# A fused attention-and-FFN block: row mean and deviation of the second layer norm by two matmul columns, ScalarE's square root and VectorE's reciprocal

## The chip, the cores and the metric

The kernel runs on one core of one Trainium2 chip, as a single launch. The metric is the device time of that launch in microseconds (us). A core has five engines that run side by side and wait for each other by semaphores: TensorE (PE, with its weight loads as PEld), VectorE (DVE), ScalarE (ACT), GpSimd (POOL) and SyncE (SP). Each engine takes its own instructions strictly in the order in which they are written; an instruction whose semaphore is not there yet holds up all that stands behind it on that engine.

## What is computed

The input is `x`, 1024 rows (4 x 256) of 256 numbers. Cut to what matters, the reference is:

```
x = x + tanh(g_xattn) * expert_mlp(layernorm(x), token_ids)      # one of 4 experts for each row
n = layernorm(x)                                                 # the second layer norm
base   = n @ W_base.T + b_base
logits = n @ router_W.T                                          # 8 router logits, the largest is taken
h      = (n @ A.T) kept for that expert alone                    # 8 experts x rank 16
x = x + tanh(g_ffn) * (base + 2 * h @ Bw)
layernorm(x) = (x - mean(x)) / sqrt(var(x) + 1e-5)
```

The change concerns the mean and the deviation of the second layer norm.

## The kernel before

The rows are sorted by expert into T = 8 tiles of 128 rows. A first half of the program routes tokens, gathers the rows and loads and turns the weights. Then come NP = 11 passes of the expert MLP: the eight tiles, and three extra passes for tiles in which two experts meet. The last pass (pass 10) belongs to the last tile. The result after the first residual is called x1 and stands in `xs`.

The second half treats each tile t so. TensorE turns x1 of the tile (`turn_x1`, line 630). ScalarE copies the turned tile out of PSUM, rounded (`x1_upper`, helper line 496, tile `x1T_hi`), and VectorE takes the rest (`x1_lower`, helper line 943, tile `x1T_lo`). `ffn_product` (line 734) is six matmuls of 392 columns: 256 of the base product, 128 of the LoRA's first product, 8 router logits. The weights have been centred, so the product needs no mean of x1; it needs only the factor rstd2 = 1/sqrt(var + eps) at the very end. VectorE finds the largest logit (`top_logit`, line 970), its index (`top_expert`, line 978) and keeps that expert's 16 columns (`keep_expert`, line 985, tile `hm`). TensorE turns `hm` (line 674), ScalarE and VectorE split it into `hmT_hi` and `hmT_lo` (the same helper lines 496 and 943), and `delta_product` (line 741) adds three matmuls to the tile's product. VectorE then forms the result (`residual2`, line 992: product times rstd2 plus `res`, where GpSimd has put x1 plus bias ahead of time, line 416), and GpSimd stores the rows by an indirect DMA (`store`, line 424).

The statistics stand beside that. ScalarE reads x1 twice for each tile (`stats2`): line 535 sums the row for the mean, line 538 squares the centred row and sums it. Each sum costs an ACTIVATE and a read of the accumulator. VectorE makes the variance (`variance2`, line 974, one column), and GpSimd raises two tiles' variances to the power -0.5 (`rstd_second`, line 420), between its stores; the stores run STORES_BEHIND = 2 tiles behind.

All engines run one loop by hand, `ITERATIONS` (i = 0 to 21). With j = i - 11, iteration i of an engine holds the pieces of pass i, i - 1 and i - 2 while there are passes, and of tiles j + 1, j - 1, j - 2 and j - 3. So the table of calls in each engine's loop is the order of the work. Around the seam of the two halves ScalarE's loop reads: `aT_hi` of pass 9, `lora_b_hi` (line 480), `aT_hi` of pass 10, `x1_upper(0)`, `x1_upper(1)`. TensorE's reads: `turn_x1(1)`, then `turn_x1(2)`, which waits for `x1T_lo` of tile 0 because it writes the same PSUM bank, then the second product of pass 10, then `ffn_product(0)`. ScalarE's function tables are loaded once, by hand, at the program's start (`preload_act_table_set`, line 440).

The order of VectorE in one iteration of the second half is this:

```
if a_tile(j - 1):
    variance2(j - 1); top_logit(j - 1)
...
if a_tile(j - 1):
    top_expert(j - 1)
if a_tile(j - 3):
    residual2(j - 3)
if a_tile(j - 2):
    hm_lower(j - 2)
if a_tile(j - 1):
    keep_expert(j - 1)
if j >= 1 and a_tile(j + 1):
    x1_lower(j + 1)
```

Of the kernel before, what the change touches and what calls it, by code (L numbers as in the profile page):

```python
# [16 lines left out]
ALU = mybir.AluOpType  # L17
ACT = mybir.ActivationFunctionType
AX_X = mybir.AxisListType.X
F32 = mybir.dt.float32  # L20
# [5 lines left out]
P = 128  # L26
# [8 lines left out]
def build_block(nc, x, token_ids, ctx_w, g_xattn, g_ffn, w_base, b_base, router_w, lora_a, lora_b, out):  # L35
# [7 lines left out]
    T = N // P  # L43
    C = N // P
    FW = D + GR + G
    TILE_SHIFT = P.bit_length() - 1
    assert E == 4 and D == 2 * P and GR == P and ctx_w.shape[1:] == (D, D) and w_base.shape == (D, D)

# [12 lines left out]
    RSTD_LATER = [(3, 5), (5, 8)]  # L61

    FFN_WEIGHTS_AT = 8
    STORES_BEHIND = 2

    WARM = {"start": 6, "ctx": 4, "x0": 2, "h0": 2}
    LOWER_ON_PE = range(2, 6)
# [8 lines left out]
    def passes_before_ffn(t):  # L76

        return max(EXTRAS_END, PASSES.index(("main", t)) + 1)
# [5 lines left out]
    with ExitStack() as stack:  # L84
        def sb(name, shape, dt=F32):
            return stack.enter_context(nc.sbuf_tensor(name, shape, dt))
# [4 lines left out]
        def sem(name):  # L91
            return stack.enter_context(nc.semaphore(name))
# [51 lines left out]
        ffn_nat = sb("ffn_nat", [P, 4, D])  # L144
        ffn_neg_mean = sb("ffn_neg_mean", [P, 4])
        ffn_ctr = sb("ffn_ctr", [P, 4, D])
        ffn_hi = sb("ffn_hi", [P, KC, FW], F32R)
        ffn_lo = sb("ffn_lo", [P, KC, FW], F32R)
        lora_b_nat = sb("lora_b_nat", [P, KC, GR])
        lora_b_ctr = sb("lora_b_ctr", [P, KC, GR])  # L150
        lora_b_hi = sb("lora_b_hi", [P, D], F32R)
# [16 lines left out]
        stat_out = sb("stat_out", [P, D])  # L168
        neg_mean2 = sb("neg_mean2", [P, T])
        sumsq2 = sb("sumsq2", [P, T])  # L170
        var2 = sb("var2", [P, T])
        rstd2 = sb("rstd2", [P, T])
        top8 = sb("top8", [P, 2, 8])
        top_index = sb("top_index", [P, 2, 8], U32)
# [97 lines left out]
        x1T_hi_done = sem("x1T_hi_done")  # L272
        x1T_lo_done = sem("x1T_lo_done")
        mean2_done = sem("mean2_done")
        sumsq2_done = sem("sumsq2_done")
        var2_done = sem("var2_done")
        rstd2_done = sem("rstd2_done")
        ffn_done = sem("ffn_done")
        top_done = sem("top_done")
# [5 lines left out]
        delta_done = sem("delta_done")  # L285
        result_done = sem("result_done")

        CONSTS = 17 + E - 1

        def passes(hi, lo, w_hi, w_lo):  # L290

# [6 lines left out]
        def column(v, n):  # L298
            return v[:, n:n + 1]
# [8 lines left out]
        def a_pass(p):  # L308
            return 0 <= p < NP

        def a_tile(t):
            return 0 <= t < T
# [18 lines left out]
        def _(pool):  # L331
# [11 lines left out]
                               pattern=[[-1, P]], channel_multiplier=1).then_inc(consts_pool, 1)  # L343
            pool.memset(ident[:], 0.0).then_inc(consts_pool, 1)
            pool.memset(minus_half[:], -0.5).then_inc(consts_pool, 1)

            def iota(out, pattern, per_partition):
                pool.iota(out, pattern, base=0, channel_multiplier=per_partition,
# [3 lines left out]
            iota(iota_slot[:], [[1, P]], 0)  # L352
            iota(token[:, :, 0], [[0, C]], C)
            iota(token[:, :, 1], [[1, C]], 0)
            pool.wait_ge(consts_pool, 7 + E - 1)
            pool.affine_select(out=ident[:], in_=ident[:], compare_op=ALU.not_equal, fill=1.0, base=0,
                               pattern=[[-1, P]], channel_multiplier=1).then_inc(consts_pool, 1)
            iota(iota_part[:], [[0, 1]], 1)
# [56 lines left out]
                pool.wait_ge(x1_done, passes_before_ffn(t))  # L415
                pool.tensor_tensor(res[:, t], xs[:, t], bias[:], ALU.add).then_inc(biased, 1)  # L416

            def rstd_second(t):
                pool.wait_ge(var2_done, t + 2)
                pool.tensor_tensor(rstd2[:, t:t + 2], var2[:, t:t + 2], minus_half[:, 0:2], ALU.pow).then_inc(rstd2_done, 2)  # L420

            def store(t):
                pool.wait_ge(result_done, t + 1)
                pool.indirect_dma_start(out_rows, bass.IndirectOffsetOnAxis(column(row_of, t), 0),  # L424
                                        res[:, t, :], None).then_inc(rows_out, 16)
# [1 line left out]
            for t in range(T):  # L427
                add_bias(t)
            for t in range(T):
                if t >= STORES_BEHIND:  # L430
                    store(t - STORES_BEHIND)
                if t % 2 == 0:
                    rstd_second(t)
            for t in range(T - STORES_BEHIND, T):
                store(t)
            pool.wait_ge(rows_out, 16 * T)

# [1 line left out]
        def _(sc):  # L439
# [12 lines left out]
            sc.wait_ge(consts_pool, CONSTS)  # L452
            sc.activation(neg_ident[:], ident[:], ACT.Copy, scale=-1.0).then_inc(neg_ident_done, 1)
            sc.activation(ident_r[:], ident[:], ACT.Copy).then_inc(ident_r_done, 1)
            sc.wait_ge(gates_in, 32)
            sc.activation(gates[:], gates_raw[:], ACT.Tanh).then_inc(gates_done, 1)
            ctx_upper(0)
# [15 lines left out]

            def ffn_upper(k):
                sc.wait_ge(ffn_turned, k + 1)
                sc.activation(ffn_hi[:, k], ps_ffn[0][:, 0:FW], ACT.Copy).then_inc(ffn_hi_done, 1)

            def lora_b_upper():
                sc.wait_ge(lora_b_turned, 1)
# [46 lines left out]
            def x1_upper(t):  # L526
                upper(t, ps_x1_turned[t % 2], D, two(x1T_hi, t), x1T_done, x1T_hi_done, ffn_done)

            def stats2(t):
                sc.wait_ge(x1_done, passes_before_ffn(t))  # L530
                if t == 0:
                    sc.wait_ge(ffn_mean_done, 4)
                else:
                    sc.wait_ge(sumsq2_done, t)
                sc.activation(stat_out[:], xs[:, t], ACT.Identity, scale=-1.0 / D,
                              accum_out=column(neg_mean2, t)).then_inc(mean2_done, 1)
                sc.wait_ge(mean2_done, t + 1)
                sc.activation(stat_out[:], xs[:, t], ACT.Square, bias=column(neg_mean2, t),  # L538
                              accum_out=column(sumsq2, t)).then_inc(sumsq2_done, 1)

            sc.wait_ge(extra_tile_done, 1)
            _, extra_at = nc.values_load_multi_w_load_instructions(
# [7 lines left out]
            for i in ITERATIONS:  # L550
                j = i - FFN_AT
                turned = (1,) if i == 0 else TURN_IN.get(i - 1, ())
                if i > 0:
                    for t in turned:
                        x_upper(t)
                for t in CENTRE_IN.get(i, ())[:1]:
                    if i > 0:
                        centre(t)
                if a_pass(i):
                    silu_of(i)  # L560
                if i == 0:
                    x_upper(1)
                    centre(2)
                for t in CENTRE_IN.get(i, ())[1:]:
                    centre(t)
                if a_pass(i - 1):
                    upper(i - 1, ps_aT_of(i - 1), D, two(aT_hi, i - 1), aT_done, aT_hi_done, y_done)
                for t in turned:
                    if t in LOWER_ON_PE:
                        x_lower_act(t)  # L570
                if j == 0:
                    x1_upper(0)
                    x1_upper(1)
                if a_tile(j):
                    stats2(j)
                if a_tile(j - 2):
                    hm_upper(j - 2)
                if j >= 1 and a_tile(j + 1):
                    x1_upper(j + 1)
                for e in EXTRA_COPIED_IN.get(i, ()):  # L580
                    extra_x(e)
                if i == 0:
                    ffn_mean(2)
                if i == FFN_WEIGHTS_AT - 1:
                    ffn_mean(3)
                if 0 <= i - FFN_WEIGHTS_AT < KC:
                    ffn_upper(i - FFN_WEIGHTS_AT)
                if i == FFN_WEIGHTS_AT + KC:
                    lora_b_upper()

        @block.tensor
        def _(pe):
# [126 lines left out]
            def ffn_product(t):  # L719
                pe.wait_ge(x1T_lo_done, t + 1)  # L720
                if t == 0:
                    pe.wait_ge(ffn_lo_done, KC)
                    pe.wait_ge(lora_b_lo_done, 1)
                if t == 1:
                    pe.wait_ge(x1_done, NP - 1)
                if t == 2:
                    pe.wait_ge(aT_lo_done, NP)
                if t == 3:
                    pe.wait_ge(act_done, NP)
                if t >= NB:  # L730
                    pe.wait_ge(result_done, t - NB + 1)
                for k in range(KC):
                    for m, (v, w) in enumerate(passes(x1T_hi[:, t % 2, k], x1T_lo[:, t % 2, k], ffn_hi[:, k], ffn_lo[:, k])):
                        last = pe.matmul(ps_second[t % NB][:, 0:FW], v, w, start=(k == 0 and m == 0),  # L734
                                         stop=(k == KC - 1 and m == 2), skip_group_check=True)
                last.then_inc(ffn_done, 1)

# [78 lines left out]
        def _(dve):  # L816
# [90 lines left out]

            def ffn_lower(k):
                dve.wait_ge(ffn_hi_done, k + 1)
                dve.tensor_tensor(ffn_lo[:, k], ps_ffn[0][:, 0:FW], ffn_hi[:, k].bitcast(F32), ALU.subtract).then_inc(ffn_lo_done, 1)  # L910

            def lora_b_lower():
                dve.wait_ge(lora_b_hi_done, 1)
# [55 lines left out]
                dve.wait_ge(ffn_done, t + 1)  # L969
                dve.max(top8[:, t % 2], ps_second[t % NB][:, D + GR:FW]).then_inc(top_done, 1)  # L970

            def variance2(t):
                dve.wait_ge(sumsq2_done, t + 1)
                dve.tensor_scalar(column(var2, t), column(sumsq2, t), 1.0 / D, EPS, ALU.mult, ALU.add).then_inc(var2_done, 1)

            def top_expert(t):
                dve.wait_ge(top_done, t + 1)
# [42 lines left out]
            for i in ITERATIONS:  # L1020
# [6 lines left out]
                if i == EXTRA_AT - 1:  # L1027
                    first_extra_x()
                if a_tile(j - 1):
                    variance2(j - 1)  # L1030
                    top_logit(j - 1)
                for t in MEASURE_IN.get(i, ())[:1]:
                    if i > 0:
                        measure(t)
# [7 lines left out]
                        extra_rstd(e)  # L1042
                if a_tile(j - 1):
                    top_expert(j - 1)
                if a_pass(i - 1):
                    lower(i - 1, ps_aT_of(i - 1), D, two(aT_hi, i - 1), two(aT_lo, i - 1), aT_hi_done, aT_lo_done, y_done)
                if a_tile(j - 3) and not a_pass(i - 2):
# [44 lines left out]
```

## Time and profile before

| what | us |
|---|---|
| median of 3 runs | 65.67 |
| lowest and highest of them | 65.54 and 66.4 |
| the execution that was profiled | 65.5 |
| span of its trace, first to last instruction | 63.8 |
| what lies outside that span | 1.7 (65.5 less 63.8) |

The profile is one execution of its own, and all times of rows are counted from the start of its span. A row of the timeline has the start, the duration, the engine, the line of the kernel, the operation, what is written and read, and in brackets how long the engine was idle just before and what ended that. Instructions of one engine overlap a little: the next can start before the one ahead has ended, so the distance from start to start is what an instruction costs its engine, and the duration is what a reader of its result waits for. The chain that ended last is followed back from the last instruction; "issue" in it is time for which the profile shows no other cause.

### The profile page before, as it was taken

What the parts mean: (1) busy time and instruction counts of PE and PEld (TensorE: products, weight loads), DVE (VectorE), ACT (ScalarE), POOL (GpSimd) and SP (SyncE); (2) the same over time, 40 slices, a digit from 0 to 9 for tenths busy, and PEclk for the clock granted to TensorE, in tenths of its full rate; (3) what the DMA queues carried; (4) which work ended last, traced back from release to release, by engine and by line L of the source; (5) the groups of instructions that cost most, each with busy time, mean ns of one, the idle gap of its engine ahead of it and who ended that gap; (6) DMA issues with size and microseconds to landing.
All of it is one profiled execution on the core that took longest, in us unless ns stands there. A gap on an engine that the chain in (4) does not pass through costs nothing.

```text
span 63.8 us, 1269 instructions
## 1 busy us (share of the span) xinstructions
PE 50.7 (79%) x329; PEld 40.8 (64%) x330; DVE 41.8 (66%) x162; ACT 37.8 (59%) x113; POOL 35.8 (56%) x66
## 2 busy tenths in 40 slices
PE   0999989756769999699879999899999999943000
PEld 0334852324749987597769988689999999732000
DVE  3049893379864784898473777864999999975000
ACT  5321677566998768746384555679988889220000
POOL 5902078888478945940005000699758878788600
PEclk9999999999999999999999999999999999999975
DMA  0369993534303200000000000000000222222220
GB/s 0 31 149 352 360 182 89 126 75 105 67 36 108 72 0 0 0 5 0 0 0 0 0 10 0 0 5 0 0 0 0 82 87 87 87 82 82 82 82 0
DMA packets 4951, 3.90 MB, mean 61 GB/s; under 512 B 2888, under 2 KB 4432, under 8 KB 4944
## 3 DMA queue, kind: packets, MB, share of 16 engines
q0 software_dynamic: 768, 2.10, 11.1%
q1 hardware_dynamic: 3888, 1.72, 10.7%
q8 instruction: 3, 0.05, 0.4%
q10 hardware_dynamic: 288, 0.00, 0.2%
q14 instruction: 4, 0.03, 0.2%
HBM read 2.77 MB, written 1.05 MB: 60 GB/s over the span
## 4 chain that ended last, share of the span: by engine, by line
PE 51%; ACT 10%; DVE 9%; issue 9%; POOL 8%; DMA 6%; ACTq 0%; DVEq 0%
PE ps_h L695 7%; PE ps_ffn L747 7%; PE ps_ffn L734 7%; PE ps_hmT L695 6%; DMA xs<-in_x,row_of 6%; POOL out_x L424 5%; ACT silu L521 4%; PE ps_aT L630 3%; PE ps_y L695 3%; PE ps_ffn L695 3%; DVE xs L965 2%; PE ps_x1T L630 2%; ACT xT L487 2%; PE ps_xT L734 2%; POOL xs L370 2%
## 5 line engine op out<-in xcount | busy, mean ns | idle before, releaser
L370 POOL DMA_INDIRECT xs<-in_x,row_of x8 | 7.9, 993 | 3.7 <-issue 1.9
L424 POOL DMA_INDIRECT out_x<-res,row_of x8 | 8.1, 1013 | 2.9 <-DVE res L992 1.7
L416 POOL TENSOR_TENSOR res<-xs,bias 128x256 f32<-128x256 f32 x8 | 5.6, 738 | 6.5 <-DVE xs L965 6.5
L695 PE MATMUL ps_h<-ctx_hi,xT 128*128 (+1 forms) x24 | 5.9, 307 | 1.8 <-DVE xT L1003 0.8
L747 PE MATMUL ps_ffn<-warm 128*128 128x512 bf16 x14 | 5.7, 554 | 1.6 <-DVE warm L828 1.5
L695 PEld LDWEIGHTS ps_h<-ctx_hi,xT 128*128 128x128 f32 x24 | 4.1, 188 | 3.1 <-issue 2.4
L949 DVE SCALAR_TENSOR_TENSOR act<-ps_h,rstd,silu 128x256 f32<-128x256 f32 x6 | 2.9, 483 | 3.5 <-ACT silu L521 3.5
L695 PE MATMUL ps_hmT<-ctx_hi,xT 128*128 (+1 forms) x20 | 4.9, 307 | 0.3 <-ACT xT L487 0.3
L501 ACT ACTIVATE xc<-xs,mv 128x256 f32<-128x256 f32 x8 | 4.1, 507 | 1.7 <-DVE mv L923 1.6
L390 POOL TENSOR_SCALAR ffn_ctr<-ffn_nat,ffn_neg_mean 128x256 f32<-128x256 f32 (+1 forms) x2 | 1.9, 925 | 5.5 <-ACT stat_out L471 5.5
L919 DVE BATCH_NORM_STATS2 stat<-xs 128x6 f32<-128x256 f32 x8 | 3.3, 411 | 2.2 <-DMA xs<-in_x,row_of 2.2
L521 ACT ACTIVATE silu<-ps_h,rstd 128x256 f32<-128x256 f32 x6 | 2.8, 471 | 2.9 <-PE ps_h L695 2.9
L949 DVE SCALAR_TENSOR_TENSOR act<-ps_hmT,rstd,silu 128x256 f32<-128x256 f32 x5 | 2.4, 480 | 2.9 <-ACT silu L521 2.9
L943 DVE TENSOR_TENSOR aT_lo<-ps_aT,aT_hi 128x256 fp32r<-128x256 f32 x10 | 4.1, 415 | 0.2 <-ACT aT_hi L496 0.2
L538 ACT ACTIVATE stat_out<-xs,neg_mean 128x256 f32<-128x256 f32 x8 | 4.1, 511 | 0.3
L496 ACT ACTIVATE hmT_hi<-ps_hmT 128x128 fp32r<-128x128 f32 x8 | 2.2, 275 | 3.1 <-PE ps_hmT L674 2.9
L695 PEld LDWEIGHTS ps_hmT<-ctx_hi,xT 128*128 128x128 f32 x20 | 3.4, 188 | 0.8 <-ACT xT L487 0.5
L630 PE MATMUL ps_aT<-ident,act 128*128 128x128 f32 x20 | 3.9, 274 | 0.0
L747 PEld LDWEIGHTS ps_ffn<-warm 128*128 128x128 bf16 x14 | 1.5, 121 | 3.6 <-issue 2.0
L496 ACT ACTIVATE aT_hi<-ps_aT 128x256 fp32r<-128x256 f32 x10 | 3.8, 375 | 0.0
L695 PE MATMUL ps_y<-ctx_hi,aT_hi 128*128 (+1 forms) x12 | 3.7, 309 | 0.0
L521 ACT ACTIVATE silu<-ps_hmT,rstd 128x256 f32<-128x256 f32 x5 | 2.3, 470 | 2.0 <-PE ps_hmT L695 2.0
(204 smaller groups left out, 183.6 us busy)
## 6 DMA issues: line engine op xcount, KB each, us to landing
ctx_nat<-in_ctx SPq DMA_DIRECT2D x4, 256.0 KB, 4.8
ffn_nat<-in_L_ffn_W_base SPq DMA_DIRECT2D x1, 256.0 KB
ffn_nat<-in_L_ffn_A SPq DMA_DIRECT2D x1, 128.0 KB
bias_raw<-in_L_ffn_b_base SPq DMA_DIRECT2D x1, 128.0 KB, 5.0
lora_b_nat<-in_L_ffn_Bw SPq DMA_DIRECT2D x2, 64.0 KB, 4.5
xs<-in_x,row_of POOLq DMA_INDIRECT x8, 3.2
out_x<-res,row_of POOLq DMA_INDIRECT x8
ids<-in_itok_BxS SPq DMA_DIRECT2D x1, 4.0 KB, 1.6
```

What stands on the lines that cost most here:

```text
L370: pool.indirect_dma_start(xs[:, t, :], None, x_rows, bass.IndirectOffsetOnAxis(row_of[:, t:t + 1], 0)).then_inc(rows_in[t], 16)
L416: pool.tensor_tensor(res[:, t], xs[:, t], bias[:], ALU.add).then_inc(biased, 1)
L424: pool.indirect_dma_start(out_rows, bass.IndirectOffsetOnAxis(column(row_of, t), 0), res[:, t, :], None).then_inc(rows_out, 16)
L496: sc.activation(hi, ps[:, 0:n], ACT.Copy).then_inc(done, 1)
L501: sc.activation(xc[:, t], xs[:, t], ACT.Identity, bias=mv1[:, t, 0:1], scale=-1.0).then_inc(centred, 1)
L521: sc.activation(silu[:, p % 2], ps_first[p % 2][:, 0:D], ACT.Silu, scale=column(rstd1, COL[p])).then_inc(silu_done, 1)
L538: sc.activation(stat_out[:], xs[:, t], ACT.Square, bias=column(neg_mean2, t), accum_out=column(sumsq2, t)).then_inc(sumsq2_done, 1)
L630: last = pe.transpose(ps[:, k * P:(k + 1) * P], source[:, k * P:(k + 1) * P], ident[:])
L695: last = pe.matmul(ps, v, w, start=(k == 0 and m == 0), stop=(k == KC - 1 and m == 2))
L734: last = pe.matmul(ps_second[t % NB][:, 0:FW], v, w, start=(k == 0 and m == 0), stop=(k == KC - 1 and m == 2), skip_group_check=True)
L747: pe.matmul(ps_ffn[0][:], warm[:, 0:P], warm[:], start=True, stop=True)
L949: dve.scalar_tensor_tensor(out=act[:, p % 2], in0=ps_first[p % 2][:, 0:D], scalar=column(rstd1, COL[p]), in1=silu[:, p % 2], op0=ALU.mult, ...
```

## The change

The mean of x1 no longer comes from ScalarE's sum. The FFN weights get two more columns, filled with -1/256 (the upper part) and 0 (the lower part), so that each `ffn_product` of now 394 columns leaves minus the row mean in the 393rd. VectorE copies that one column out (`copy_mean`, right behind `top_logit`). ScalarE squares as before, one iteration later than it did (`stats2(j - 1)` in place of `stats2(j)`, and behind `x1_upper`), and for each two tiles takes the square root of variance plus eps (`std2_pair`). VectorE inverts it (`invert_std`, ahead of `residual2` of the first of the two tiles). GpSimd has only the stores left. ScalarE's square root needs another set of tables, which is loaded by hand at the end of ScalarE's iteration 10.

```
-            def rstd_second(t):
-                pool.wait_ge(var2_done, t + 2)
-                pool.tensor_tensor(rstd2[:, t:t + 2], var2[:, t:t + 2], minus_half[:, 0:2], ALU.pow).then_inc(rstd2_done, 2)
...
             for t in range(T):
-                if t >= STORES_BEHIND:
-                    store(t - STORES_BEHIND)
-                if t % 2 == 0:
-                    rstd_second(t)
-            for t in range(T - STORES_BEHIND, T):
                 store(t)
...
+            pool.memset(mean_column[:], 1.0).then_inc(consts_pool, 1)
+            pool.memset(eps_column[:], EPS).then_inc(consts_pool, 1)
...
+            for k in range(KC):
+                sc.activation(ffn_hi[:, k, MEAN:FWM], mean_column[:], ACT.Copy, scale=-1.0 / D).then_inc(mean_columns_done, 1)
+                sc.activation(ffn_lo[:, k, MEAN:FWM], mean_column[:], ACT.Copy, scale=0.0).then_inc(mean_columns_done, 1)
...
             def stats2(t):
-                sc.wait_ge(x1_done, passes_before_ffn(t))
...
-                sc.activation(stat_out[:], xs[:, t], ACT.Identity, scale=-1.0 / D,
-                              accum_out=column(neg_mean2, t)).then_inc(mean2_done, 1)
                 sc.wait_ge(mean2_done, t + 1)
                 sc.activation(stat_out[:], xs[:, t], ACT.Square, bias=column(neg_mean2, t),
                               accum_out=column(sumsq2, t)).then_inc(sumsq2_done, 1)
+
+            def std2_pair(t):
+                sc.wait_ge(sumsq2_done, t + 2)
+                sc.activation(std2[:, t:t + 2], sumsq2[:, t:t + 2], ACT.Sqrt, bias=eps_column[:], scale=1.0 / D).then_inc(std2_done, 2)
...
-                if a_tile(j):
-                    stats2(j)
                 if a_tile(j - 2):
                     hm_upper(j - 2)
                 if j >= 1 and a_tile(j + 1):
                     x1_upper(j + 1)
+                if a_tile(j - 1):
+                    stats2(j - 1)
+                    if j % 2 == 0:
+                        std2_pair(j - 2)
...
+                if i == NP - 1:
+                    sc.preload_act_table_set("sqrt_and_others")
...
-                        last = pe.matmul(ps_second[t % NB][:, 0:FW], v, w, start=(k == 0 and m == 0),
+                        last = pe.matmul(ps_second[t % NB][:, 0:FWM], v, w, start=(k == 0 and m == 0),
...
-            def variance2(t):
-                dve.wait_ge(sumsq2_done, t + 1)
-                dve.tensor_scalar(column(var2, t), column(sumsq2, t), 1.0 / D, EPS, ALU.mult, ALU.add).then_inc(var2_done, 1)
+            def copy_mean(t):
+                dve.tensor_copy(column(neg_mean2, t), ps_second[t % NB][:, MEAN:MEAN + 1]).then_inc(mean2_done, 1)
+
+            def invert_std(t):
+                dve.wait_ge(std2_done, t + 2)
+                dve.reciprocal(rstd2[:, t:t + 2], std2[:, t:t + 2]).then_inc(rstd2_done, 2)
...
                 if a_tile(j - 1):
-                    variance2(j - 1)
                     top_logit(j - 1)
+                    copy_mean(j - 1)
...
+                if a_tile(j - 3) and j % 2 == 1:
+                    invert_std(j - 3)
```

How the instructions stand. First ScalarE at the seam of the two halves, from the copy of the turned LoRA weights (`lora_b_hi`) on; `aT_hi<-ps_xT` belongs to pass 10, the `x1T_hi` below it to tiles 0, 1 and 2. Before:

```order
L480 ACTIVATE lora_b_hi<-ps_ffn 128x256 [waits lora_b_turned]
L496 ACTIVATE aT_hi<-ps_xT 128x256 [waits y_done,aT_done]
L496 ACTIVATE x1T_hi<-ps_x1T 128x256 [waits x1T_done]
L496 ACTIVATE x1T_hi<-ps_aT 128x256 [waits x1T_done]
L535 ACTIVATE stat_out,neg_mean<-xs 128x256 [waits ffn_mean_done,x1_done]
L538 ACTIVATE stat_out,sumsq<-xs,neg_mean 128x256 [waits mean2_done]
L535 ACTIVATE stat_out,neg_mean<-xs 128x256 [waits sumsq2_done,x1_done]
L538 ACTIVATE stat_out,sumsq<-xs,neg_mean 128x256 [waits mean2_done]
L496 ACTIVATE x1T_hi<-ps_x1T 128x256 [waits ffn_done,x1T_done]
```

The same place of ScalarE in the changed kernel:

```order
L480 ACTIVATE lora_b_hi<-ps_ffn 128x256 [waits lora_b_turned]
L594 ACT_TABLE_LOAD
L496 ACTIVATE aT_hi<-ps_xT 128x256 [waits y_done,aT_done]
L496 ACTIVATE x1T_hi<-ps_x1T 128x256 [waits x1T_done]
L496 ACTIVATE x1T_hi<-ps_aT 128x256 [waits x1T_done]
L496 ACTIVATE x1T_hi<-ps_x1T 128x256 [waits ffn_done,x1T_done]
L535 ACTIVATE stat_out,sumsq<-xs,neg_mean 128x256 [waits mean2_done,ffn_mean_done]
L496 ACTIVATE hmT_hi<-ps_hmT 128x128 [waits hmT_done]
L496 ACTIVATE x1T_hi<-ps_aT 128x256 [waits ffn_done,x1T_done]
```

The table load stands between `lora_b_hi` and the `aT_hi` of pass 10, and four sums of two tiles are gone from between the `x1T_hi` of tiles 1 and 2.

Next VectorE in iteration 14 (j = 3): the logits of tile 2 (in `ps_xT`), the result of tile 0 (in `ps_ffn`). Before:

```order
L974 TENSOR_SCALAR var2<-sumsq2 128x1 [waits sumsq2_done]
L970 MAX top8<-ps_xT 128x8 [waits ffn_done]
L978 MAX_INDEX top_index<-top8,ps_xT 128x8 [waits top_done]
L992 SCALAR_TENSOR_TENSOR res<-ps_ffn0,rstd2,res 128x256 [waits biased,rstd2_done,delta_done]
L943 TENSOR_TENSOR hmT_lo<-ps_hmT,hmT_hi 128x128 [waits hmT_hi_done]
L985 SCALAR_TENSOR_TENSOR hm<-lora_expert,top_index,ps_xT 128x128 [waits hmT_done,index_done]
L943 TENSOR_TENSOR x1T_lo<-ps_x1T,x1T_hi 128x256 [waits ffn_done,x1T_hi_done]
```

The same iteration of VectorE in the changed kernel:

```order
L976 MAX top8<-ps_xT 128x8 [waits ffn_done]
L979 COPY neg_mean2<-ps_xT 128x1
L987 MAX_INDEX top_index<-top8,ps_xT 128x8 [waits top_done]
L983 RECIPROCAL rstd2<-std2 128x2 [waits std2_done]
L1001 SCALAR_TENSOR_TENSOR res<-ps_ffn0,rstd2,res 128x256 [waits biased,rstd2_done,delta_done]
L949 TENSOR_TENSOR hmT_lo<-ps_hmT,hmT_hi 128x128 [waits hmT_hi_done]
L994 SCALAR_TENSOR_TENSOR hm<-lora_expert,top_index,ps_xT 128x128 [waits hmT_done,index_done]
L949 TENSOR_TENSOR x1T_lo<-ps_x1T,x1T_hi 128x256 [waits ffn_done,x1T_hi_done]
```

The variance is gone from ahead of the maximum, a copy of one column stands behind it, and a reciprocal stands ahead of the result, in every second iteration only (j = 3, 5, 7, 9).

Last, GpSimd's end: the bias added for the last tiles, then the stores. Before:

```order
L416 TENSOR_TENSOR res<-xs,bias 128x256 [waits x1_done] x7
L420 TENSOR_TENSOR rstd<-var,minus_half 128x2 [waits var2_done]
L424 DMA out_x<-res,row_of 1024x256 [waits result_done]
L420 TENSOR_TENSOR rstd<-var,minus_half 128x2 [waits var2_done]
L424 DMA out_x<-res,row_of 1024x256 [waits result_done] x2
L420 TENSOR_TENSOR rstd<-var,minus_half 128x2 [waits var2_done]
L424 DMA out_x<-res,row_of 1024x256 [waits result_done] x2
L420 TENSOR_TENSOR rstd<-var,minus_half 128x2 [waits var2_done]
L424 DMA out_x<-res,row_of 1024x256 [waits result_done] x3
```

GpSimd's end in the changed kernel, from the LoRA weights on:

```order
L413 TENSOR_SCALAR lora_b_ctr<-lora_b_nat,lora_gate 128x256 [waits lora_b_in,lora_gate_done]
L416 TENSOR_SCALAR bias<-bias_raw,gates 128x256 [waits bias_in]
L396 TENSOR_SCALAR ffn_ctr<-ffn_nat,ffn_neg_mean 8x256 [waits ffn_mean_done]
L422 TENSOR_TENSOR res<-xs,bias 128x256 [waits x1_done,bias_done]
L422 TENSOR_TENSOR res<-xs,bias 128x256 [waits x1_done] x7
L426 DMA out_x<-res,row_of 1024x256 [waits result_done] x8
```

The four powers are gone; the eight stores stand one behind the other.

## Rows read from the trace of the kernel before

**Rows 1.** The page's first part: busy time, share of the span, instructions

```profile
PE 50.7 (79%) x329; PEld 40.8 (64%) x330; DVE 41.8 (66%) x162; ACT 37.8 (59%) x113; POOL 35.8 (56%) x66
```

**Rows 2.** Chain that ended last: start, us, what; the seam, and one tile's round

```profile
41.77 0.09 issue
41.87 0.41 PE ps_x1T L630 x2
...
47.34 1.07 PE ps_h L734 x6
...
49.10 1.07 PE ps_ffn L734 x6
```

**Rows 3.** The same chain, its end

```profile
54.66 0.27 issue
...
55.91 0.72 POOL rstd L420
...
59.43 0.96 POOL out_x L424
```

**Rows 4.** Timeline of ScalarE: the program's start, and the seam

```profile
0.79 1.28 ACT L440 ACT_TABLE_LOAD   x1 [0.79 <-PEq L1081]
...
3.14 0.31 ACT L453 ACTIVATE neg_ident<-ident 128x128 fp32r<-128x128 f32 x1 [1.07 <-POOL lora_expert L348]
...
39.78 0.38 ACT L480 ACTIVATE lora_b_hi<-ps_ffn 128x256 fp32r<-128x256 f32 x1 [0.40 <-PE ps_ffn L624]
40.15 0.38 ACT L496 ACTIVATE aT_hi<-ps_xT 128x256 fp32r<-128x256 f32 x1
40.88 0.39 ACT L496 ACTIVATE x1T_hi<-ps_x1T 128x256 fp32r<-128x256 f32 x1 [0.34 <-PE ps_x1T L630]
...
45.82 0.37 ACT L496 ACTIVATE x1T_hi<-ps_aT 128x256 fp32r<-128x256 f32 x1
46.09 0.41 ACT L535 ACTIVATE stat_out<-xs 128x256 f32<-128x256 f32 x1
```

**Rows 5.** Timeline of VectorE: the seam, an iteration of the second half, the end of a later one

```profile
41.29 0.42 DVE L943 TENSOR_TENSOR x1T_lo<-ps_x1T,x1T_hi 128x256 fp32r<-128x256 f32 x1 [0.29 <-ACT x1T_hi L496]
...
48.15 0.42 DVE L943 TENSOR_TENSOR x1T_lo<-ps_x1T,x1T_hi 128x256 fp32r<-128x256 f32 x1
48.48 0.14 DVE L974 TENSOR_SCALAR var<-sumsq 128x1 f32<-128x1 f32 x1
48.54 0.16 DVE L970 MAX8 top<-ps_h 128x8 f32<-128x8 f32 x1
...
48.82 0.17 DVE L978 FIND_INDEX8 top_index<-top,ps_h 128x8 uint32<-128x8 f32 x1
49.03 0.48 DVE L992 SCALAR_TENSOR_TENSOR res<-ps_ffn,rstd,res 128x256 f32<-128x256 f32 x1
...
54.10 0.16 DVE L978 FIND_INDEX8 top_index<-top,ps_xT 128x8 uint32<-128x8 f32 x1
54.18 0.47 DVE L992 SCALAR_TENSOR_TENSOR res<-ps_ffn,rstd,res 128x256 f32<-128x256 f32 x1
```

**Rows 6.** Timeline of ScalarE in the last tiles

```profile
53.63 0.51 ACT L538 ACTIVATE stat_out<-xs,neg_mean 128x256 f32<-128x256 f32 x1
54.05 0.19 ACT L538 ACTIVATION_READ_ACCUMULATOR stat_out<-xs,neg_mean 128x1 f32 x1
...
55.74 0.28 ACT L496 ACTIVATE hmT_hi<-ps_hmT 128x128 fp32r<-128x128 f32 x1 [1.25 <-PE ps_hmT L674]
```

**Rows 7.** Timeline of VectorE: the results of tiles 6 and 7

```profile
57.05 0.48 DVE L992 SCALAR_TENSOR_TENSOR res<-ps_xT,rstd,res 128x256 f32<-128x256 f32 x1 [0.46 <-PE ps_xT L741]
...
58.47 0.48 DVE L992 SCALAR_TENSOR_TENSOR res<-ps_h,rstd,res 128x256 f32<-128x256 f32 x1 [0.71 <-PE ps_h L741]
```

**Rows 8.** The page's TensorE clock in 40 equal slices, in tenths of full speed

```profile
PEclk9999999999999999999999999999999999999975
```

**Rows 9.** Timeline of TensorE early in the expert passes

```profile
16.34 0.44 PE L640 MATMUL ps_xT<-ident,xc 128*128 128x128 f32 x2 [1.01 <-ACT xc L501]
```

More of the change, by code:

```diff
@@ L45, in build_block @@
     FW = D + GR + G
+    MEAN = FW
+    FWM = FW + 2
     TILE_SHIFT = P.bit_length() - 1
@@ L63, in build_block @@
     FFN_WEIGHTS_AT = 8
-    STORES_BEHIND = 2
     WARM = {"start": 6, "ctx": 4, "x0": 2, "h0": 2}
@@ L146, in build_block @@
         ffn_ctr = sb("ffn_ctr", [P, 4, D])
-        ffn_hi = sb("ffn_hi", [P, KC, FW], F32R)
-        ffn_lo = sb("ffn_lo", [P, KC, FW], F32R)
+        mean_column = sb("mean_column", [P, 2])
+        eps_column = sb("eps_column", [P, 1])
+        ffn_hi = sb("ffn_hi", [P, KC, FWM], F32R)
+        ffn_lo = sb("ffn_lo", [P, KC, FWM], F32R)
         lora_b_nat = sb("lora_b_nat", [P, KC, GR])
@@ L170, in build_block @@
         sumsq2 = sb("sumsq2", [P, T])
-        var2 = sb("var2", [P, T])
+        std2 = sb("std2", [P, T])
         rstd2 = sb("rstd2", [P, T])
@@ L274, in build_block @@
         mean2_done = sem("mean2_done")
+        mean_columns_done = sem("mean_columns_done")
+        std2_done = sem("std2_done")
         sumsq2_done = sem("sumsq2_done")
-        var2_done = sem("var2_done")
         rstd2_done = sem("rstd2_done")
@@ L286, in build_block @@
         result_done = sem("result_done")
-        CONSTS = 17 + E - 1
+        CONSTS = 19 + E - 1
         def passes(hi, lo, w_hi, w_lo):
@@ L354, in _ @@
             iota(token[:, :, 1], [[1, C]], 0)
-            pool.wait_ge(consts_pool, 7 + E - 1)
+            pool.wait_ge(consts_pool, 9 + E - 1)
             pool.affine_select(out=ident[:], in_=ident[:], compare_op=ALU.not_equal, fill=1.0, base=0,
@@ L475, in ffn_upper @@
                 sc.wait_ge(ffn_turned, k + 1)
-                sc.activation(ffn_hi[:, k], ps_ffn[0][:, 0:FW], ACT.Copy).then_inc(ffn_hi_done, 1)
+                sc.activation(ffn_hi[:, k, 0:FW], ps_ffn[0][:, 0:FW], ACT.Copy).then_inc(ffn_hi_done, 1)
             def lora_b_upper():
@@ L723, in ffn_product @@
                     pe.wait_ge(lora_b_lo_done, 1)
+                    pe.wait_ge(mean_columns_done, 2 * KC)
                 if t == 1:
@@ L909, in ffn_lower @@
                 dve.wait_ge(ffn_hi_done, k + 1)
-                dve.tensor_tensor(ffn_lo[:, k], ps_ffn[0][:, 0:FW], ffn_hi[:, k].bitcast(F32), ALU.subtract).then_inc(ffn_lo_done, 1)
+                dve.tensor_tensor(ffn_lo[:, k, 0:FW], ps_ffn[0][:, 0:FW], ffn_hi[:, k, 0:FW].bitcast(F32), ALU.subtract).then_inc(ffn_lo_done, 1)
             def lora_b_lower():
```

## The prediction, before the run

> **What bounds the kernel now.** I read the page's shares first, then the chain that ended last, then the timelines of ScalarE, VectorE and GpSimd from the last expert passes on. The shares [rows 1] name no engine that is full over the whole span, so a stage has to be read for what ends last in it.
>
> In the second half that is TensorE. Its chain goes through one tile's round without a pause: the six product matmuls of one tile start at 47.34, those of the next at 49.10, so a tile costs 1.76 us [rows 2]. No wait stands between. VectorE is nearly as full, but with a little room: the result of tile 1 starts 0.21 us after the index search ahead of it (48.82 to 49.03), where the same pair can stand 0.08 apart (54.10 to 54.18). So VectorE waited about 0.13 in that round for TensorE's delta matmuls [rows 5].
>
> At the end the chain leaves TensorE for VectorE and GpSimd: a result is done, 0.27 us later its store starts, then a power of 0.72 us stands between the stores, and the last store starts at 59.43 [rows 3]. What follows that store's start, 63.8 less 59.43, I take as unchanged.
>
> At the seam of the two halves TensorE stands still for only 0.09 us, at 41.77, ahead of `turn_x1(2)` at 41.87 [rows 2]. That one waits for `x1T_lo` of tile 0, which VectorE writes from 41.29 to 41.71 [rows 5], out of the `x1T_hi` that ScalarE writes from 40.88 to 41.27 [rows 4]. So there is no reserve there: what comes later on ScalarE comes later on TensorE, and everything behind TensorE moves along.
>
> **The change part by part.**
>
> The table load. It is one instruction of 1.28 us (the one at the program's start [rows 4]), and it stands behind `lora_b_hi`, which ends at 39.78 + 0.38 = 40.16. So it runs to 41.44, and with 0.02 to issue the next, `aT_hi` of pass 10 starts at 41.46 in place of 40.15 [rows 4]. `x1T_hi` of tile 0 follows 0.27 later, as two ScalarE instructions do that read PSUM and don't wait (45.82 to 46.09 [rows 4]): 41.73 in place of 40.88. The engine had been idle there for 0.34, which is what the load eats first. It is done at 42.12. On VectorE `aT_lo` of pass 10 comes first, at 41.46 + 0.38 + 0.03 = 41.87, and `x1T_lo` of tile 0 behind it by the 0.33 of such a pair (48.15 to 48.48 [rows 5]): 42.20 in place of 41.29. That is 0.91 later, and so are `turn_x1(2)`, the second product of pass 10 and the first FFN product. Nothing hides it: TensorE has no other work ahead of the waiting transpose in its order, and behind it it runs without a pause. **+0.91.**
>
> After a stop of this length the clock should hold: TensorE stood idle for 1.01 us ahead of 16.34 [rows 9], and the row of granted clocks shows its top digit, the 2.4 GHz level, until two slices from the end, where no matmul is left [rows 8].
>
> Two more columns. The product's 392 columns take 1.07 us for six matmuls [rows 2], so two columns more take 1.07 x 2/392 = 0.005 for a tile, and eight tiles 0.04. All of it is on TensorE's path. **+0.04.** The other additions of the first half (two fills on GpSimd, four ACTIVATEs of two columns on ScalarE) stand ahead of 5 us, where both engines wait for others afterwards: nothing.
>
> ScalarE's sums. Eight passes over a row for the mean and their accumulator reads go. ScalarE doesn't bound the tiles' rounds, its copies there wait for TensorE, so this buys nothing; but it leaves room for the square roots.
>
> VectorE's round. The variance goes: it cost 0.06 from start to start (48.48 to 48.54), and so the maximum comes that much earlier at best. The copy of one column comes behind the maximum. Nothing in the trace shows this instruction; its nearest row is the 0.16 of the maximum over eight columns of the same PSUM bank. The search behind it waits for the maximum's own result in any case, from 48.54 to about 48.74, so between 0 and 0.16 of it shows; I take 0.06, the slot of the variance, since these small instructions start before the one ahead has ended. The reciprocal of two numbers, in every second round, has its result waited for at once by `residual2`. It too is shown by no row; it lies between the variance's slot (0.06) and its duration plus a semaphore (0.14 + 0.03 = 0.17 [rows 5]); I take 0.17. So in two rounds VectorE gains 2 x 0.06, pays 2 x 0.06 + 0.17, and had 2 x 0.13 to spare. TensorE stays the bound. **0.**
>
> The end. GpSimd's four powers go, 0.72 each; of these only the last counts, the one that pushed the stores of tiles 5 to 7 together [rows 3]. Without it the last store waits for the last result alone. That result starts at 58.47 and takes 0.48 [rows 7], the store starts 0.27 later [rows 3]: 59.22 in place of 59.43. **-0.21**, and not 0.72, since the results of tiles 6 and 7 were not there sooner.
>
> What the end pays: the result of tile 6 now needs the deviation of tiles 6 and 7 together. In times of before, `hmT_hi` of tile 6 starts at 55.74 [rows 6], the squaring of tile 7 some 0.18 later, at 55.92, its accumulator is read out at 55.92 + 0.42 + 0.19 = 56.53 [rows 6], the root takes between that read's 0.19 and a whole row's 0.51 (0.25, since it has two columns), the reciprocal 0.17, and three hops of 0.03: 57.04. The result of tile 6 started at 57.05 [rows 7]. So it just fits; I put 0.05 for it, 0 to 0.32 by the bounds. **+0.05.**
>
> The sum: 0.91 + 0.04 - 0.21 + 0.05 = +0.79 on the profiled execution's 65.5, that is 66.29. On the median of 65.67 it would be 66.46. I say 66.3.
>
> One rule speaks against the change more strongly. The trace shows the load itself at 1.28 us, and the next ACTIVATE 1.07 us after its end, at 3.14, when GpSimd's constants were ready [rows 4]. The Trainium skill (ScalarE: Activation LUTs, What ACT_TABLE_LOAD costs) puts every switch to a different set at about 2.66 us, a load of 1283 ns and a drain of about 1380 ns. By that rule the sum would be some 1.38 larger, about 67.7 by an estimate from that page; the trace agrees on the load, and no run here shows such a drain.
>
> **The rivals.**
>
> *The pause after the load.* The new tables could keep the next ACTIVATE waiting. The row at the start bounds this pause: at most 1.07, since there the next ACTIVATE started as soon as its inputs came [rows 4]; at least 0. At its full length all of it is on the path behind the load: 66.29 + 1.07 = 67.36, slower by 2.8% than 65.5. For it speaks that the row can't exclude it, against it that this ACTIVATE showed no lag behind the GpSimd instruction that it names.
>
> *The load is hidden.* If ScalarE could load its tables beside its other work, while it waits for TensorE's turned LoRA weights (0.40) and for x1 (0.34 [rows 4]), then `x1T_hi` would not be later. It decides at the seam: as soon as `x1T_lo` of tile 0 is done by 41.7, TensorE doesn't stop. Then 0.04 - 0.21 + 0.05 is left, 65.4: not slower. Against it stands the order, where the load has `lora_b_hi` ahead and the `aT_hi` behind on one engine.
>
> *VectorE becomes the bound.* If the copy shows at its full 0.16 and the reciprocal at 0.17, two rounds pay 2 x (0.16 - 0.06) + 0.17 = 0.37 against 0.26 to spare: 0.11 more for each pair of tiles, 0.44 for all four pairs, 66.7. For it speaks how little room VectorE has, against it that the search behind the copy waits anyway.
>
> That the change doesn't take GpSimd out is no rival: the order shows that four powers go and eight stores stay.
>
> **How the numbers follow.** The forecast has a chance of 0.62, with a range of its own from 66.0 to 66.6 (a seam of 0.8 to 1.0, an end of 0 to 0.32). The pause after the load has 0.14, the hidden load 0.12, VectorE as the bound 0.10, anything else 0.02. The range from 65.5 to 67.1 takes in the forecast, VectorE's case, shorter pauses and a load that is hidden in part. A measurement of this kernel can tell about 2% from no change, 1.3 us. Slower by more than that are most pauses and a little of the rest: 0.16. Faster by 1.3 us has no mechanism, as no part that could bring it lies on TensorE's path: 0.01. Within 2%: 0.83.
>
> **What would show it.** In the trace after, a table load of about 1.28 us at 40.2, `aT_hi` of pass 10 directly behind it, and TensorE idle for about 1.0 ahead of `turn_x1(2)`, at 42.8. Then a round of 1.77 us a tile, as before. At the end a store 0.27 behind each result, and the last store at about 60.2. The prediction is wrong if ScalarE's next ACTIVATE starts well after the load's end, if TensorE's stop at the seam is much shorter than 0.9, if the round grows beyond 1.8 with VectorE named as what TensorE waits for, or if the result of tile 6 waits long for the reciprocal.

## The result

The changed kernel takes 66.74 us (median of 4 runs, 66.61 to 67.08) against 65.67 before. The ratio is 1.0157, with a 95% interval from 1.0081 to 1.0232: slower, by 1.07 us on the medians; since the interval holds 1.02, a loss of more than 2% is not excluded. The profiled execution took 66.68 with a span of 65.0, where the span before was 63.8.

The shares hardly moved against [rows 1]; ScalarE and GpSimd have less to do, and that bought no time:

```profile
PE 51.0 (78%) x329; PEld 40.9 (63%) x330; DVE 42.0 (65%) x166; ACT 36.5 (56%) x106; POOL 32.8 (50%) x64
```

Where the time went is in the chain that ended last of the changed kernel (start, us, what), at the seam, at one tile's round, and at the end:

```profile
39.78 0.38 issue
40.15 1.28 ACT L594
41.44 0.01 issue
41.45 0.39 ACT aT_hi L496
...
42.77 0.41 PE ps_x1T L635 x2
...
48.26 1.10 PE ps_h L740 x6
...
56.25 0.54 PE ps_ffn L747 x3
...
56.94 0.02 ACT hmT_hi L496
...
57.11 0.60 ACT stat_out L535 x2
...
57.79 0.30 ACT std L540
...
58.19 0.18 DVE rstd L983
...
58.45 0.06 DVE res L1001
...
58.85 0.29 DVE hmT_lo L949
...
59.18 0.63 PE ps_h L747 x3
...
59.84 0.49 DVE res L1001
60.34 0.27 issue
60.60 0.96 POOL out_x L426
```

Read it in three steps. At the seam the table load is itself on the chain: 40.15 to 41.43, the next ACTIVATE at 41.45, and `turn_x1(2)` at 42.77 where it stood at 41.87 [rows 2]. That is 0.90 later. In the rounds six product matmuls now take 1.10 or 1.09 where they took 1.07 [rows 2]. And near the end the chain takes a new way: before, it left TensorE at 52.63 for VectorE's pieces up to the result of tile 4, and then for the power and the stores [rows 3]; now it stays on TensorE until 56.91 and goes through the squares of tile 7, the root and the reciprocal, to the result of tile 6. The power of GpSimd is gone from it, and the last store starts 0.27 after its result.

The timeline of TensorE says the rest of the rounds: the last product starts at 54.91 (53.92 before), so 0.09 more than the seam's 0.90 has come together there, and the delta product of tile 5 starts 1.25 behind the last product's start, where it had 1.16 (53.92 to 55.08):

```profile
54.91 0.43 PE L740 MATMUL ps_h<-ffn_hi,x1T_hi 128*128 128x394 f32 x1
...
56.16 0.38 PE L747 MATMUL ps_ffn<-lora_b_hi,hmT_hi 128*128 128x256 f32 x1
```

It waited there for `hmT_lo` of tile 5. The timeline of VectorE shows why. Against [rows 5], where the result followed the index search by 0.08 when nothing held it, it now follows by 0.41 in a round that has a reciprocal:

```profile
46.48 0.16 DVE L976 MAX8 top<-ps_ffn 128x8 f32<-128x8 f32 x1
46.56 0.14 DVE L979 COPY neg_mean<-ps_ffn 128x1 f32<-128x1 f32 x1
46.67 0.09 DVE L987 MATCH_VALUE_LOAD top_index<-top,ps_ffn 128x8 f32 x1
...
53.42 0.16 DVE L987 FIND_INDEX8 top_index<-top,ps_ffn 128x8 uint32<-128x8 f32 x1
53.53 0.48 DVE L1001 SCALAR_TENSOR_TENSOR res<-ps_h,rstd,res 128x256 f32<-128x256 f32 x1
...
55.02 0.17 DVE L987 FIND_INDEX8 top_index<-top,ps_xT 128x8 uint32<-128x8 f32 x1
55.17 0.17 DVE L983 RECIPROCAL rstd<-std 128x2 f32<-128x2 f32 x1
55.43 0.49 DVE L1001 SCALAR_TENSOR_TENSOR res<-ps_ffn,rstd,res 128x256 f32<-128x256 f32 x1
55.83 0.28 DVE L949 TENSOR_TENSOR hmT_lo<-ps_hmT,hmT_hi 128x128 fp32r<-128x128 f32 x1
```

The reciprocal and what waits for it take 0.26 from start to start (55.17 to 55.43). The reciprocal itself starts 0.15 behind the search and not 0.08, which fits a wait for ScalarE's root of tiles 4 and 5; that root ends at 55.07:

```profile
54.77 0.30 ACT L540 ACTIVATE std<-sumsq,eps_column 128x2 f32<-128x2 f32 x1
```

From the root's end to the reciprocal's start there are 0.10 here, and 0.10 again at the end, where the trace names the root as what VectorE waited for (58.09 to 58.19). In the round of tile 0, where the root had ended early enough (47.85), the two steps on VectorE are 0.08 and 0.24 (search at 47.90, reciprocal at 47.98, result at 48.22). So about 0.07 of the 0.41 is put down to the root's lateness, an estimate from these rows that no run tests by itself. `hmT_lo` of tile 5 ends at 56.11, and the delta product starts at 56.16. The copy of the mean, on the other hand, costs almost nothing: maximum, copy and first step of the search take 0.19 from start to start, where maximum and search without the copy took 0.20 (48.54 to 48.74).

One row of ScalarE matters for what follows. Behind the `x1T_hi` of tile 1 the engine has nothing to do for 2.68 us:

```profile
45.06 0.38 ACT L496 ACTIVATE x1T_hi<-ps_x1T 128x256 fp32r<-128x256 f32 x1 [2.68 <-PE ps_ffn L740]
```

### The profile page after: what moved, and what is told of

Its sections match the earlier page's. It is cut to its first block, busy times and chain, and to the rows that moved or that the text cites. A ratio compares the mean times of both kernels' runs of the same rounds, so it can differ in the third digit from the quotient of the medians.

```text
span 65.0 us, 1269 instructions
## 1 busy us (share of the span) xinstructions
PE 51.0 (78%) x329; PEld 40.9 (63%) x330; DVE 42.0 (65%) x166; ACT 36.5 (56%) x106; POOL 32.8 (50%) x64
## 4 chain that ended last, share of the span: by engine, by line
PE 54%; ACT 13%; DVE 9%; issue 8%; DMA 5%; POOL 3%; DVEq 0%; ACTq 0%
PE ps_h L700 7%; PE ps_ffn L753 7%; PE ps_ffn L740 7%; PE ps_hmT L700 6%; DMA xs<-in_x,row_of 5%; ACT silu L521 4%; PE ps_xT L740 4%; PE ps_h L740 3%; PE ps_y L700 3%; PE ps_aT L635 3%; PE ps_ffn L747 2%; PE ps_ffn L700 2%; ACT L594 2%; ACT xT L487 2%; POOL xs L376 2%
```

## The experiments

In the profiled executions the first half came up to 0.2 us earlier or later from kernel to kernel. So the traces are compared from the seam on: from the start of `turn_x1(2)` to the start of the last store. What the seam itself costs is not in that figure. The times are medians, the ratios are to the kernel before, with 95% intervals.

| kernel | us | ratio | seam to last store, us |
|---|---|---|---|
| before | 65.67 | | 41.87 to 59.43: 17.56 |
| changed | 66.74 | 1.0157 (1.0081 to 1.0232) | 42.77 to 60.60: 17.83 |
| e1_load_late | 65.98 | 1.0063 (1.0028 to 1.0097) | 42.06 to 59.91: 17.85 |
| e2_load_alone | 66.59 | 1.0200 (1.0138 to 1.0262) | 42.82 to 60.39: 17.57 |
| e3_root_only | 65.90 | 1.0044 (1.0021 to 1.0066) | 41.87 to 59.78: 17.91 |
| e4_split_last | 65.71 | 1.0012 (0.9980 to 1.0045) | 41.94 to 59.60: 17.66 |
| e5_singles | 65.51 | 0.9981 (0.9958 to 1.0005) | 41.92 to 59.39: 17.47 |
| e6_root_seam | 66.33 | 1.0113 (1.0080 to 1.0145) | 42.68 to 60.15: 17.47 |
| e7_cols400 | 67.03, one run | | 42.72 to 60.86: 18.14 |

In the experiments' runs the kernel before took 65.71 and 65.68.

### The load elsewhere, and the load alone

The first takes the load from the seam to the place where ScalarE idled.

```
                 if j == 0:
                     x1_upper(0)
                     x1_upper(1)
+                    sc.preload_act_table_set("sqrt_and_others")
...
-                if i == NP - 1:
-                    sc.preload_act_table_set("sqrt_and_others")
```

> The changed kernel with the table load one iteration later, behind x1T_hi of tile 1, where ScalarE stood idle for 2.68 us. Theory (the load at the seam stops TensorE through x1T_hi of tile 0): TensorE's stop ahead of turn_x1(2) shrinks from 1.01 to about 0.1, ffn_product(0) starts at about 42.8 in place of 43.71, all behind it comes 0.9 earlier, the time is about 65.8 (66.74 less 0.9). Rival (the rounds of VectorE and the wider product cost the time, the stop at the seam would be made up for later): the time stays above 66.4.

It took 65.98, 0.76 less than the changed kernel and 0.18 above the 65.8 expected. The timeline of ScalarE in that kernel:

```profile
41.07 0.39 ACT L496 ACTIVATE x1T_hi<-ps_x1T 128x256 fp32r<-128x256 f32 x1 [0.34 <-PE ps_x1T L634]
42.02 0.39 ACT L496 ACTIVATE x1T_hi<-ps_aT 128x256 fp32r<-128x256 f32 x1 [0.56 <-PE ps_aT L634]
42.42 1.28 ACT L575 ACT_TABLE_LOAD   x1
44.38 0.39 ACT L496 ACTIVATE x1T_hi<-ps_x1T 128x256 fp32r<-128x256 f32 x1 [0.67 <-PE ps_ffn L739]
```

The load is still 1.28, but the engine waits another 0.67 behind it for TensorE: it is hidden whole. In this execution the first half had come 0.2 later, so the seam shows 0.71 of the 0.9 (42.77 to 42.06); from the seam on, 17.85 against 17.83, nothing changed.

The second adds to the kernel before the load alone, in the line and at the place of the change.

```
                 if i == FFN_WEIGHTS_AT + KC:
                     lora_b_upper()
+                if i == NP - 1:
+                    sc.preload_act_table_set("sqrt_and_others")
```

> The kernel before with nothing but the table load added, at the place where the change has it. Theory: TensorE stops for about 1.0 us ahead of turn_x1(2), the last store moves by 0.9 from 59.43 to 60.3, the time is about 66.6 (65.67 plus 0.9). Rival (the stop is made up for in the rounds behind it): within 0.2 us of 65.67.

66.59, which is 0.88 above the 65.71 of the kernel before beside it. Three of its four runs lie from 66.56 to 66.60; the ratio in the table counts the fourth, 67.44, too. The chain that ended last in that kernel has the load at the seam and the power between the stores again at the end:

```profile
40.21 1.28 ACT L591
41.49 0.01 issue
41.50 0.39 ACT aT_hi L496
...
42.82 0.41 PE ps_x1T L632 x2
...
56.86 0.72 POOL rstd L420
...
60.39 0.96 POOL out_x L424
```

From the seam on it is 17.57 against 17.56: the stop is made up for nowhere. Both say the same: the load at the seam is the largest part of the loss.

### The mean by ScalarE's sum, with the root kept

This takes the columns and the copy away, so that ScalarE sums the row again; the load stands behind `x1T_hi` of tile 1, as in e1, and the reciprocal ahead of the index search.

```
-                    copy_mean(j - 1)
+                if a_tile(j - 3) and j % 2 == 1:
+                    invert_std(j - 3)
...
+                sc.activation(stat_out[:], xs[:, t], ACT.Identity, scale=-1.0 / D,
+                              accum_out=column(neg_mean2, t)).then_inc(mean2_done, 1)
...
-                if a_tile(j - 1):
-                    stats2(j - 1)
-                    if j % 2 == 0:
-                        std2_pair(j - 2)
+                if a_tile(j):
+                    stats2(j)
+                    if j % 2 == 1:
+                        std2_pair(j - 1)
```

> The load late as in the first of these kernels, and the mean by ScalarE's sum as before: no columns, no copy on VectorE; the root on ScalarE and the reciprocal on VectorE stay, the reciprocal ahead of the index search, so that its result is ready when the tile's result needs it. Theory (the columns cost 0.10, the reciprocal in front of a result 0.21, the late statistics of tile 7 0.17, and the stores gain 0.21): all three costs go, the round is 1.76 us, the last store is at 59.2 to 59.5, since x1T_hi of tile 2 may be 0.2 late behind the load; the time is 65.4 to 65.8. Rival (the root itself, or a load anywhere, is what costs): 66.2 or more.

The time of 65.90 lies just outside the expected 65.4 to 65.8, and the last store, at 59.78, well behind the expected 59.2 to 59.5. The rounds are at fault. The chain that ended last shows three pieces of TensorE longer than in any other kernel, 1.33, 0.51 and 1.20, where 1.2, 0.36 and 1.07 are the rule:

```profile
45.46 1.33 PE ps_xT L733 x6
...
47.01 0.51 PE ps_ffn L740 x3
...
47.63 1.20 PE ps_h L733 x6
```

The timeline of ScalarE suggests a reason: the sums begin only behind the load, and `hmT_hi` of tile 0 stands behind the root.

```profile
42.22 1.28 ACT L570 ACT_TABLE_LOAD   x1
43.51 0.42 ACT L527 ACTIVATE stat_out<-xs 128x256 f32<-128x256 f32 x1
...
46.05 0.29 ACT L535 ACTIVATE std<-sumsq,eps_column 128x2 f32<-128x2 f32 x1
46.26 0.26 ACT L488 ACTIVATE hmT_hi<-ps_hmT 128x128 fp32r<-128x128 f32 x1
```

The same place was free in the kernel with the columns, where only copies stood there. To tell this reason from a cost of the root itself, e6 puts the load of this kernel back at the seam.

> The kernel with the mean by ScalarE's sum, root and reciprocal kept, but the table load back at the seam, where the change has it. Theory (with the load behind x1T_hi of tile 1, ScalarE's sums of tiles 0 to 2 came late and held up hmT_hi and x1T_hi for three rounds; at the seam the load shifts TensorE and ScalarE alike): TensorE stops for 1.0 ahead of turn_x1(2), the three rounds that took 1.9 us go back to about 1.77, and from turn_x1(2) to the last store there are 17.4 us in place of 17.9; the time is 66.2 to 66.5. Rival (the root and the reciprocal themselves are what made that kernel slow behind the seam): 17.9 us again, and the time is 66.7 or more.

From the seam on 17.47 in place of 17.91 (17.4 was expected), and the three pieces are back at 1.20, 0.36 and 1.07 in the chain that ended last:

```profile
46.26 1.20 PE ps_xT L734 x6
...
47.69 0.36 PE ps_ffn L741 x3
...
48.16 1.07 PE ps_h L734 x6
```

The two kernels differ in the place of the load alone, so it was the late load ahead of ScalarE's sums. Neither of the two places is free in both forms: at the seam the load stops TensorE, and behind `x1T_hi` of tile 1 it is free only where the columns have taken the sums off ScalarE. At this place that is what the columns are worth; whether a third place would be free without them was not tried. And e6 shows a tail without the columns, but with the root, 0.09 shorter than before.

### The late deviations

e4 keeps the late load and takes the root and the reciprocal of tiles 6 and 7 one by one, that of tile 7 behind `hm_lower(7)`.

```
-                    if j % 2 == 0:
-                        std2_pair(j - 2)
+                    if j - 1 >= T - 2:
+                        std2_of(j - 1, j)
+                    elif j % 2 == 0:
+                        std2_of(j - 2, j)
...
+                if j - 2 == T - 1:
+                    invert_std(T - 1, T)
```

> The load late, and the last two tiles' roots and reciprocals taken one by one, so that the result of tile 6 doesn't wait for the squares of tile 7. Theory (the wait of result 6 for tile 7's deviation costs 0.17 to 0.2): result 6 follows its delta product as it did before (0.66 from start to start, in place of 0.86), the time is 0.15 to 0.2 below that of the kernel with the late load alone. Rival (the last two tiles are bound by TensorE's transposes and the splits of hmT): no difference.

17.66 against 17.85 from the seam on: 0.19 saved; the median fell by 0.27, to 65.71. The squares of tile 7 are gone from the chain that ended last.

e5 does that for every tile: a root in each round, and each reciprocal behind the copy of the next tile's mean, a round ahead of the result that needs it.

```
                     copy_mean(j - 1)
+                    if a_tile(j - 2):
+                        invert_std(j - 2)
...
-                if a_tile(j - 3) and j % 2 == 1:
-                    invert_std(j - 3)
```

> The load late, a root for each tile in its own round, and a reciprocal for each tile right behind the copy of the next tile's mean, ahead of the index search, so that no result waits for a reciprocal just issued. Theory (in the changed kernel a reciprocal right in front of a result costs 0.26 in each second round, which made TensorE late by 0.2 at tile 5, and the late deviation of tile 7 costs 0.2): from the start of turn_x1(2) to the last store 17.45 us, against 17.83 in the changed kernel, 17.56 before and 17.66 with only the last two tiles taken one by one; the time is about 0.2 below that last kernel, near 65.5. Rival (VectorE is full, and eight small reciprocals in place of four cost it more than they save): 65.7 or more, and TensorE waits for hmT_lo in several rounds.

17.47 from the seam on, 65.51 in time: as the theory had it. The timeline of VectorE shows the result 0.08 behind the search again, in the round where the changed kernel had 0.41:

```profile
54.32 0.17 DVE L985 FIND_INDEX8 top_index<-top,ps_xT 128x8 uint32<-128x8 f32 x1
54.40 0.47 DVE L999 SCALAR_TENSOR_TENSOR res<-ps_ffn,rstd,res 128x256 f32<-128x256 f32 x1
```

Eight reciprocals in place of four cost less than four at the wrong place. The roots, too, come a round ahead of the results, so this kernel does not tell apart what the reciprocal's place cost and what its wait for the root cost. This version is 1.2 us faster than the changed kernel; against the kernel before its ratio of 0.9981 has an interval that holds 1, so it is not shown to beat that.

### The width of the product

> The changed kernel with eight columns for the mean in place of two, all but one of them unused: a product of 400 columns. A product of 392 columns takes 1.07 us for its six matmuls, one of 394 took 1.09. If the cost goes by the column, 0.5 ns each, 400 take 1.09 and 394 should have taken 1.075; if two columns cost what 394 showed, 0.01 for each column of the six, 400 take 1.15 and the time grows by 0.45 against the changed kernel.

The edit is `FWM = FW + 8` in place of `FW + 2`, with the constant that fills the columns widened to match. The chain that ended last has six matmuls at 1.10, and from the first product's start to the last one's there are 11.25 us (43.65 to 54.90), where 394 columns took 11.20 and 392 took 11.10 (11.18 or 11.19 in e1, e4 and e5, 11.09 in e2):

```profile
48.23 1.10 PE ps_h L740 x6
```

So eight columns cost 0.15 in all and the first two 0.10 of it. The second guess (0.45 more) is out. The first, by the column, fits the eight, but two of them should have cost 0.04; why they cost 0.10 stays open. The 67.03 of this run and its 18.14 contain another thing, told at the end.

## Why the prediction was right, and where its steps missed

The forecast was 66.3 with a range from 65.5 to 67.1; 66.74 is inside, slower as forecast, and more than forecast: it lies outside the 66.0 to 66.6 that the forecast gave for its own mechanism, and the profiled execution lost 1.18 (65.5 to 66.68) where the sum had 0.79. The largest term held; three smaller ones were off. By its own steps:

- **The table load, +0.91.** `turn_x1(2)` came 0.90 later, by the path that the step names: `aT_hi` of pass 10 at 41.45 (41.46 forecast), `x1T_lo` of tile 0 at 42.20 on the timeline. e2 shows the load alone to cost 0.88 in time, e1 that the loss goes where the load is covered. The rival of a hidden load falls with it: the `aT_hi` behind the load starts only at its end, and TensorE stands still for about 1.0 ahead of `turn_x1(2)`.
- **The pause after the load.** None shows: the next ACTIVATE starts within 0.02 of the load's end in the changed kernel and in e2, and at 43.51 behind the load's end at 43.50 in e3. By the rule of the Trainium skill (ScalarE: Activation LUTs, What ACT_TABLE_LOAD costs), a switch of sets is a load of 1283 ns and a drain of about 1380 ns. The load agrees with the traces, the drain appears in none of them, and the trace decides.
- **Two more columns, +0.04.** They cost 0.10 between the first product and the last one. The term was mis-sized; e7 puts the whole cost of wider products at 0.15 for eight columns.
- **VectorE's round, 0.** This step failed. It gave the reciprocal 0.17 and set that against the 0.26 of room in two rounds; measured, it takes 0.24 to 0.26 up to the result's start. It also put the reciprocal's wait for ScalarE's root at nothing inside the rounds; by the estimate above that wait is about 0.07 in the round of tile 4. There the result comes 0.41 behind the search where 0.08 is the least. In the rounds up to tile 4 TensorE hardly noticed. But where the transposes of x1 have run out and the round is shorter (1.55 from product to product, 53.36 to 54.91, in place of 1.77 to 1.79), `hmT_lo` of tile 5 came too late: the delta product that reads it started 0.09 later and ran 0.12 longer up to the next transpose (56.16 to 56.63, against 55.08 to 55.43 before), 0.21 together. e5, which takes the roots and the reciprocals a round ahead of the results, brings 0.19 beyond e4. The step looked at the average room of a round and not at the last rounds, where there is none. The copy of the mean, which it charged with 0.06, came to nothing.
- **What the end pays, +0.05.** The wait for tile 7's deviation cost 0.20: from `hmT_hi` of tile 6 to the result of tile 6 there are 1.51 (56.94 to 58.45), where there were 1.31 (55.74 to 57.05). The bounds (0 to 0.32) held it, the value taken was at the wrong end: the root took 0.30 rather than 0.25, and each of the three hand-overs 0.09 or 0.10 rather than 0.03. Of the signs of being wrong that the prediction names, this one came in part: the result of tile 6 did wait for the reciprocal. e4 takes the wait out and gains 0.19.
- **The stores, -0.21.** The last store starts 0.27 behind its result, and no power stands between the stores, as forecast: from the last result's start to the last store's there are 0.76 (59.84 to 60.60), where there were 0.96 (58.47 to 59.43), so 0.20 is gained.

The sum of the measured terms is 0.90 + 0.09 + 0.21 + 0.20 - 0.20 = 1.20, where the 0.09 is what the last product's start has beyond the seam's 0.90. The last store is 1.17 later (60.60 less 59.43); the other 0.03 were gained from the result of tile 6 to that of tile 7 (1.39 from start to start, in place of 1.42).

VectorE as the bound of the rounds was a rival at 66.7. The time came near its number, by another mechanism, so that nearness is luck: the rounds stayed TensorE's (1.77 to 1.79 us), and it was single waits at the end that added up, most of the excess over the forecast being 0.21 and 0.15 there.

## What to carry to other kernels

A switch of ScalarE's tables is 1.28 us on that engine's own queue: look for the longest idle time of ScalarE behind its last use of the old set, and move the load there, and look again after every edit that changes what ScalarE does, since the place may be free only by that edit. A small operation in front of its consumer costs its whole latency with the hand-over (0.24 to 0.26 for two reciprocals), and any wait for what it reads comes on top; in e5 the same operation a round ahead costs nothing that shows. Slack that is read as an average over rounds says nothing about the last rounds, where the work that made it has run out.

## What the runs showed of the hardware that was not expected

TensorE's granted clock fell within the kernel's last matmuls in one execution (e7). The stretches of one microsecond of that kernel read (start and end, length, busy time of PE, PEld, DVE, ACT and POOL with their counts, granted clock, DMA share, GB/s):

```profile
58.00:59.00 1.00, 0.29 (x3) 0.06 (x1) 0.75 (x3) 0.34 (x2) 0.52 (x1) 1.00 0.03 8
59.00:60.00 1.00, 0.85 (x3) 0.62 (x3) 0.09 (x1) 0.00 (x0) 0.83 (x1) 0.64 0.36 131
60.00:61.00 1.00, 0.06 (x1) 0.00 (x0) 0.48 (x1) 0.00 (x0) 0.27 (x2) 0.50 0.32 115
```

From 59 to 60 the granted clock is 0.64 and then 0.50, the lower level of 1.2 GHz, and the last three delta matmuls take 0.92 us, where the changed kernel needs 0.63 at a granted clock of 1.00:

```profile
59.00:60.00 1.00, 0.62 (x3) 0.41 (x3) 0.29 (x2) 0.00 (x0) 0.79 (x1) 1.00 0.37 131
```

TensorE had been busy for 0.29 of the microsecond ahead in e7 and for 0.32 in the changed kernel, so what let the clock fall in the one and not in the other is not shown. In e1 and e5 it fell within 59.25 to 59.50 too, but their last matmuls had ended by 59.2, and it cost nothing; in the changed kernel it held beyond 61. So the same tail cost 0.29 more in e7's execution, and that is most of what e7 shows above the changed kernel.
